# An attention and FFN layer with masked key copies replaced by zeroed key tiles, and reordered preparation

### Which function is being tuned?

```python
# B = 4 batches, S = 512 tokens, D = 128, H = 16 heads of HD = 8; heads(x): (b, s, D) -> (b, h, s, HD)
q, k, v = heads(hs @ Wq.T + bq), heads(hs @ Wk.T + bk), heads(hs @ Wv.T + bv)
eq, ek = heads(hs @ Weq.T + beq), heads(hs @ Wek.T + bek)
decay = exp(-0.1 * abs(pos[:, None] - pos[None, :]))
attn = softmax((q @ k.T + 0.5 * (eq @ ek.T) * decay) / sqrt(HD))
a, p = sigmoid(hs @ amp_w.T + amp_b), tanh(hs @ ph_w.T + ph_b) * pi      # one of each for a head and token
sup = einsum('bhsd,hod->bhso', v, mix_w) + mix_b
mixed = v + 0.3 * a * cos(p) * sup + 0.3 * a * sin(p) * roll(sup, 1, axis=-1)
ctx = attn @ mixed
x = layernorm(hs + layernorm(hs + ctx @ Wo.T + bo) * ln_g + ln_b)
x = layernorm(x + (fp8(x / s_in) @ fp8(kernel / s_k) * (s_in * s_k) in bf16) + bias)
```

### What was edited?

The stack rows are ordered by kind (48 entangled, then 48 plain), and the key stacks hold, beside the two faces, a middle region for diagonal tiles. Key factors are set to zero for the first tile of one face and the last of the other, and the entangled rows of the middle region are zero. So each score row of tiles is one or two matmuls over the stack, the entangled products contract over the 48 entangled rows, and Kd with both its copies is gone. The plain projections are split without faces; scale factors go into the weights, which are now reordered on the chip. Each part is stored to scratch once, scratch has room for two batches, and a group takes 15 loads. Batch 1 is prepared ahead of the heads, and batches 2 and 3 one piece in each of groups 1 to 8. All value products come before the first scores, mixing is moved up in part, the quantization has two steps fewer, ending steps stand in earlier slots, and the loop is written out. `Rm` becomes a ring of nine heads. Waits that only this needs are changed with it.

```diff
+KE = TERMS * HD
+KR = 2 * KE
 MP = 3
 SUP, DECAY, ENT, EPS = 0.3, 0.1, 0.5, 1e-5
 SCALE = 1.0 / math.sqrt(HD)
 NEG = -3.0e38
 
 
-GROUPS = ((0, 3), (3 * R, 2), (5 * R, 1))
+GROUPS = ()
+SLOTS = ((0, 3, (0, 0)), (3, 2, (1, 0)), (5, 1, (2, 0)))
...
-        Kd = sb("Kd", [P, 2, 2, S], bf16)
-        fixed_all = sb("fixed", [P, NT * (S + P)])
-        R_all = sb("R_sb", [P, 2, NT * (S + P)])
-        Rm = sb("Rm", [P, 2, GH, NT, P])
+        PLAIN_AT = GH * S
+        FACE = PLAIN_AT + GH * S // 2
+        KW = FACE + GH * S
+        Kst = sb("Kst", [P, NG * KW + 2 * FACE - KW], bf16)
+        face_tile = lambda f, j, t: (FACE // P) * f + NT * j + t
+        plain_tile = lambda j, t: PLAIN_AT // P + 2 * j + t - 1
...
+        fixed_all = sheet[:, 0:NT * S]
+        fixed_diag = fixed_all.rearrange("p (t n) -> p t n", t=NT)[:, :, 0:P]
+        window = lambda t: sheet[:, PITCH * t:PITCH * t + S]
+        scored = lambda i, t: sheet[:, REACH + (i * NT + t) * S:REACH + (i * NT + t + 1) * S]
+        scored_diag = [sheet[:, REACH + i * NT * S:REACH + i * NT * S + NT * STEP]
+                       .rearrange("p (t n) -> p t n", t=NT)[:, :, 0:P] for i in range(2)]
...
+        PIECES_AT = {4 * b - 7 + k: (b, k) for b in range(2, B) for k in range(4)}
+
+        def rm_slot(b, c, j):
+
+            return (4 * (4 * b + c) + j + RING - 1) % RING
...
-                sp.dma_start(scratch[b, k % 2, k // 2].rearrange("f p r h n -> (r h) (f p) n"),
-                             what.rearrange("p f a n -> p (f a) n")).then_inc(s, 16)
+
+                if b >= 2:
+                    for g in range(NG):
+                        sp.wait_ge(stacks_in[g], loaded(b - 2))
+                to = rows_of[b % 2, k % 2]
+                for f in range(faces(b, k).start, faces(b, k).stop):
+                    e = 2 if k < 2 else f if k % 2 else 1 - f
+                    sp.dma_start(to[e].rearrange("t r h n -> (r h) t n"), what[:, f, :, :]).then_inc(s, 16)
...
-                heads = slice(4 * (g % 2), 4 * (g % 2) + 4)
-                for row, n in GROUPS:
-                    for f in range(2):
-                        rows = lambda st_: st_[row:row + n * R, g, f, :, :].rearrange("p j n -> p (j n)")
-                        keys = scratch[bb, 1, g // 2, f, 0:n, :, heads, :].rearrange("a r h n -> r a (h n)")
-                        queries = scratch[bb, 0, g // 2, f, 3 - n, :, heads, :].rearrange("r h n -> r (h n)")
-                        sp.dma_start(rows(Kst), keys).then_inc(stacks_in[g], 16)
-                        sp.dma_start(rows(Qst), queries.unsqueeze(1).broadcast_to([R, n, GH * S]))\
-                            .then_inc(stacks_in[g], 16)
...
+                heads = slice(GH * g, GH * g + GH)
+                for side in (1, 0):
+                    for first, n, position in SLOTS:
+                        slots = slice(position[side], position[side] + n)
+                        for kind in range(2):
+                            rows = slice(KE * kind + HD * first, KE * kind + HD * (first + n))
+                            if side == 0:
+                                dst = Qst[rows, g, :, :, :].rearrange("p f j n -> p f (j n)")
+                            else:
+                                dst = both_faces(rows, g)
+                            if kind == 0:
+                                src = rows_of[b % 2, side, 0:2, slots, :, heads, :].rearrange("f t r h n -> (t r) f (h n)")
+                            else:
+                                src = rows_of[b % 2, side, 2, slots, :, heads, :].rearrange("t r h n -> (t r) (h n)")
+                                src = src.unsqueeze(1).broadcast_to([HD * n, 2, GH * S])
+                            sp.dma_start(dst, src).then_inc(stacks_in[g], 16)
+                        if side == 1:
+                            sp.dma_start(stack(rows, g)[:, PLAIN_AT:FACE].rearrange("p (h n) -> p h n", h=GH),
+                                         rows_of[b % 2, 1, 2, slots, :, heads, P:S - P].rearrange("t r h n -> (t r) h n"))\
+                                .then_inc(stacks_in[g], 16)
...
+            for G in range(B * NG):
...
+                ready = PIECES_AT.get(G - 1)
+                late = ready is not None and ready[1] == 2
+                if ready is not None and not late:
+                    store_parts(*ready)
+                if G + 3 < B * NG:
+                    load_stacks(G + 3)
+                if late:
...
-                    hold(pe, stacks_in[g], (LOADS * 16) * b + (LOADS * 16) * (1 + c // NG))
-                hold(pe, ek_alone_ready, 16 * b + (4 * c + j + 1))
+                    hold(pe, stacks_in[g], loaded(b + c // NG))
                 hold(pe, fixed_ready, 16 * b + (4 * c + j))
                 for t in range(NT):
+                    f = 1 if t == NT - 1 else 0
                     tile = slice(t * P, t * P + P)
-                    e = mm(EB[:, tile], Qst[0:KR, g, 0, j, tile], Kd[0:KR, j % 2, 1, tile], start=True, stop=True)
+                    e = mm(EB[:, tile], Qst[0:KE, g, f, j, tile], keys(slice(0, KE), g, face_tile(f, j, t)),
+                           start=True, stop=True)
                 e.then_inc(e_ready, 1)
 
             def scores(b, c, j, t):
@@ -375,15 +479,22 @@
 
                 hold(pe, r_ready, 64 * b + (16 * c + i - (1 if i in (1, 15) else 2)))
                 bank = score_bank(i)
+                by_tile = bank[:, :].rearrange("p (b n) -> p b n", n=P)
+                rows = slice(0, KR)
+                below = lambda first, n, to, step=1: mm(by_tile[:, to:to + n, :], Qst[rows, g, 0, j, tile],
+                                                       keys(rows, g, first, n, step), start=True, stop=True)
+                above = lambda first, n, to, step=1: mm(by_tile[:, to:to + n, :], Qst[rows, g, 1, j, tile],
+                                                       keys(rows, g, first, n, step), start=True, stop=True)
                 if t == 0:
-                    hold(pe, k_alone_ready, 16 * b + (4 * c + j + 1))
-                s = mm(bank[:, tile], Qst[0:KR, g, 0, j, tile], Kd[0:KR, j % 2, 0, tile], start=True, stop=True)
-                if t > 0:
-                    s = mm(bank[:, 0:t * P], Qst[0:KR, g, 0, j, tile], Kst[0:KR, g, 0, j, 0:t * P],
-                           start=True, stop=True)
-                if t < NT - 1:
-                    s = mm(bank[:, (t + 1) * P:S], Qst[0:KR, g, 1, j, tile],
-                           Kst[0:KR, g, 1, j, (t + 1) * P:S], start=True, stop=True)
+                    s = above(face_tile(1, j, 0), NT, 0)
+                if t == 1:
+                    below(face_tile(0, j, 0), 2, 0, plain_tile(j, 1) - face_tile(0, j, 0))
+                    s = above(face_tile(1, j, 2), 2, 2)
+                if t == 2:
+                    below(face_tile(0, j, 0), 2, 0)
+                    s = above(plain_tile(j, 2), 2, 2, face_tile(1, j, 3) - plain_tile(j, 2))
+                if t == NT - 1:
+                    s = below(face_tile(0, j, 0), NT, 0)
                 s.then_inc(s_ready, 1)
...
-            def k_alone(b, c, j):
-
-                g = c % NG
-                if j == 0:
-                    hold(act, stacks_in[g], (LOADS * 16) * b + (LOADS * 16) * (1 + c // NG))
-                hold(act, s_ready, 64 * b + (16 * c + 4 * j - 4))
-                nc.scalar.activation(Kd[0:KR, j % 2, 0, :], Kst[0:KR, g, 0, j, :], ACT.Copy, scale=km_sb[0:KR, 0:1])\
-                    .then_inc(k_alone_ready, 1)
...
+            early_plain(0, 0)
+            early_plain(0, 1)
...
+            def split(b, k, step, source=proj):
+
+              n = piece(b, k)
+              own = home(n)[:, faces(b, k), :, :]
+              if step == 0:
+                hold(pool, proj_copied, n)
+                hold(pool, parts_ready, n - 1)
+                if k >= 2:
+                    both = source.unsqueeze(1).broadcast_to([P, 2, S])
+                    nc.gpsimd.tensor_tensor(faced, both, fac_sb[k % 2][:, :, :], ALU.mult)\
+                        .then_inc(faced_ready, 1)
+                else:
+                    hold(pool, hi_ready, n)
+                    nc.gpsimd.tensor_tensor(faced[:, 0, :], source, own[:, 0, place(k, 0), :], ALU.subtract)\
+                        .then_inc(left_ready, 1)
+                    hold(pool, left_ready, n)
+                    pool.sem_inc(faced_ready, 1)
+              if step == 1:
+                hold(pool, hi_ready, n)
+                nc.gpsimd.tensor_tensor(faced, faced, own[:, :, place(k, 0), :], ALU.subtract)\
+                    .then_inc(left_ready, 1)
+              if step == 2:
+                hold(pool, mid_ready, n)
+                left = faced[:, 0:1 if k < 2 else 2, :]
+                nc.gpsimd.tensor_tensor(own[:, :, place(k, 2), :], left, own[:, :, place(k, 1), :], ALU.subtract)\
+                    .then_inc(parts_ready, 1)
...
+            dve.wait_ge(in_fac[0], 16)
+            early_piece(2, EB, 1, parts_early[0])
```

(147 more changed lines are left out.)

536 lines of the change are left out of this document (301 added, 235 removed).

### What does the profiler show before the change?

One profiled execution on the slowest core, in us unless ns is written; L12 is line 12 of the kernel. 1 busy time (PEld: TensorE's weight loads), 2 busy tenths in 40 slices (PEclk: granted clock), 3 DMA queues, 4 the chain that ended last, 5 costly groups with the idle time before them and its releaser, 6 DMA issues. The chain is left out here.

```text
span 472.7 us, 8372 instructions
## 1 busy us (share of the span) xinstructions
PE 324.7 (69%) x2308; PEld 179.7 (38%) x2308; DVE 370.2 (78%) x918; ACT 238.7 (50%) x405; POOL 243.1 (51%) x276
## 2 busy tenths in 40 slices
PE   2364556968896888687675778696786998869401
PEld 0163433534443445343342444343343464424100
DVE  2936999898979978888973788989977988973453
ACT  0305104757766666556362476557372775657211
POOL 4441675768765865556453385456553433522131
PEclk9755896889989999797776799888775999969955
DMA  7269690555475745360828118270636920000000
GB/s 233 75 152 222 161 190 2 127 79 128 76 146 123 137 111 94 107 98 2 183 46 175 25 62 140 78 124 0 147 55 157 172 34 2 2 3 0 22 0 22
DMA packets 31240, 43.93 MB, mean 93 GB/s; under 512 B 6618, under 2 KB 24410, under 8 KB 31194
## 3 DMA queue, kind: packets, MB, share of 16 engines
q1 hardware_dynamic: 29570, 43.12, 42.6%
q10 hardware_dynamic: 1632, 0.39, 0.5%
HBM read 29.40 MB, written 13.63 MB: 91 GB/s over the span
## 5 line engine op out<-in xcount | busy, mean ns | idle before, releaser
L595 ACT ACTIVATE PT<-ST 128x512 f32<-128x512 f32 x248 | 144.5, 595 | 129.1 <-PE ST L413 104.2
L978 DVE CUSTOM_DVE_ANT_0 R_sb<-SB,fixed 128x512 f32<-128x512 f32 x256 | 169.3, 684 | 34.0 <-PE SB L382 13.4
L716 POOL TENSOR_TENSOR Rm<-R_sb,mx 128x512 f32<-128x512 f32 x64 | 66.8, 1047 | 53.6 <-PE ST L413 32.7
L408 PE MATMUL ST<-id_sb,Rm 128*128 128x128 f32 x248 | 78.2, 315 | 2.5 <-ACT PT L595 1.5
L380 PE MATMUL SB<-Kd,Qst 96*128 96x128 bf16 x256 | 61.3, 239 | 24.2 <-DVE mx L978 22.8
L424 PE MATMUL CB<-PT,Vst 128*32 128x512 f32 x512 | 77.6, 682 | 0.4 <-ACT PT L595 0.4
L961 DVE TENSOR_SCALAR Kd<-Kst,km_sb 96x512 bf16<-96x512 bf16 x64 | 63.5, 991 | 1.7 <-DMA Qst<-stacks 1.7
L380 PEld LDWEIGHTS SB<-Kd,Qst 96*128 96x128 bf16 x256 | 26.7, 105 | 87.5 <-DVE mx L978 67.8
L366 PE MATMUL EB<-Kd,Qst 96*128 96x128 bf16 x256 | 28.5, 241 | 44.5 <-DVE Kd L961 42.8
L382 PE MATMUL SB<-Kst,Qst 96*128 96x128 bf16 (+2 forms) x192 | 57.7, 301 | 0.0
L385 PE MATMUL SB<-Kst,Qst 96*128 96x384 bf16 (+2 forms) x192 | 57.7, 301 | 0.0
(11 more groups left out here) (144 smaller groups left out, 494.8 us busy)
## 6 DMA issues: line engine op xcount, KB each, us to landing
stacks<-parts SPq DMA_DIRECT2D x14, 768.0 KB, 4.1
Kst<-stacks SPq DMA_DIRECT2D x32, 192.0 KB, 4.9
Qst<-stacks SPq DMA_DIRECT2D x32, 192.0 KB, 5.1
Kst<-stacks SPq DMA_DIRECT2D x32, 128.0 KB, 5.4
Qst<-stacks SPq DMA_DIRECT2D x32, 128.0 KB, 5.4
Kst<-stacks SPq DMA_DIRECT2D x32, 64.0 KB, 5.2
Qst<-stacks SPq DMA_DIRECT2D x32, 64.0 KB, 5.2
stacks<-R_sb SPq DMA_DIRECT2D x2, 768.0 KB, 3.7
```

The lines of the kernel that those rows point to most:

```text
L408: s = mm(bank[:, tile], Rm[:, c % 2, j, t, :], id_sb[:, :], start=True, stop=True, is_transpose=True)
L595: nc.scalar.activation(PT[:, t % 2, j, :], turned_bank(b, c, 4 * t + j)[:, :], ACT.Exp).then_inc(exp_ready, 1)
L716: nc.gpsimd.tensor_tensor(Rm[:, g % 2, j, :, :], scored_diag[j % 2], m, ALU.subtract).then_inc(rm_ready, 1)
L978: v.tensor_tensor_reduce(out=scored[j % 2][:, t, :], in0=score_bank(4 * j + t)[:, :], in1=fixed[:, t, :], scale=1.0, scalar=NEG, op0=ALU.a ...
```

### What were the times without the change?

| | before |
|---|---|
| time, median of 3 runs | 473.22 us (471.69 to 474.79) |
| profiled execution, own time / span | 474.72 / 472.7 us |
| PE busy / VectorE busy | 324.7 us (69%) / 370.2 us (78%) |
| ScalarE busy / GpSimd busy | 238.7 us (50%) / 243.1 us (51%) |
| mean granted TensorE clock | 0.833 of full speed |
| DMA moved | 43.93 MB |

### What was expected?

VectorE set the heads' pace before; afterwards TensorE, the busier engine, was to bind at 87% busy. 473.2 - 54 + 4 - 4 = 419, with a little gain from less sharing 417 us, 8 times in 10 within 398 to 438.

### What happened to the run time?

New time over old: 0.8783, so faster.

The changed kernel takes 419.19 us (median of 4 runs, 414.06 to 422.32), against 474.0 us for the kernel before over the same runs: 54.8 us less. The ratio of the two is 0.8783 with a 95% interval of 0.8691 to 0.8876; it is taken from the executions in the faster of two states in which these kernels run, for the changed one those of 414.06 and 418.01 us, and so makes some 58 us. Its profiled execution took 414.06 us, with a span of 412.3 us.

A forecast was written before the change was run, and what follows sets the result against it.

The forecast's parts named there:

- the copies cost 59 us on the path: From 67 to 414 us, VectorE loses 59 masked key copies, 59.0 us; the stretch gets 54 us shorter with TensorE busier.
- sharing between VectorE and GpSimd is worth a little: Whole kernel: less sharing between the two engines brings a little gain, from 419 to 417 us.
- the busier engine then binds: From 67 to 414 us, TensorE at about 255 us becomes busier than VectorE at 237.6; at 87% busy it needs 293 us.
- preparation costs 4 us: Before the first completion at 42.84 us, batch 1's keys and all value products come first: 4 us added.
- the end gains 4 us: Behind the heads, the chain ending at 468.81 us loses two quantizing steps and gets batch 2's ending sooner: 4 us less.
- The way to slower, late stack loads: Last 13 groups each wait some 5 us more for 15 loads: about 482 us; slower by over 1% had chance 0.04.

### Why the size was right, and where its steps were not

**What made the kernel 55 us faster.** Before, VectorE set the pace of the heads: 296.65 us busy in a stretch of 347 us. The change lightens that stage from two sides. It drops VectorE's 64 masked key copies (63.5 us, 991 ns each), and it gives GpSimd less splitting (94.9 us of operations become 53.4), which had held up these copies and other instructions of VectorE. Each side alone takes about the same off the kernel before: leaving the copies out took it from about 474 to 439.4 us (ratio 0.9288), and keeping them but narrowing GpSimd's splitting operations to an eighth took it to 441.5 us (0.9275), with the copies at 479 ns and VectorE busy for 46 us less. Both together reached 425.9 us (0.8989), not the 406 us that a plain sum would give. Writing out the loop over batches 1 and 2 is a separate 12 us (0.9747). Both copies (VectorE's and ScalarE's) out and the loop written out gave 428.4 us (0.9048) of the whole change's 0.8783, so these carry some 45 of the 58 us that the ratio makes.

**Where the rest lies.** The copies and the rest of the change act in different groups of four heads. Groups 8 and 12 took 36.1 and 32.6 us before; there the former batch's quantizing and additions are bunched on VectorE, busy for 27.3 us in each. Leaving VectorE's copies out changed nothing in these two (37.5 and 33.1 us), but took the other 13 groups behind group 0 from 280.7 to 250.0 us, as low as the changed kernel's 256.3. The changed kernel brought groups 8 and 12 down to 22.4 and 20.2 us, 26.1 us in all or half of what groups 1 to 15 gained. Writing out the loop alone brought them to 31.1 and 29.3 us, narrowing the splitting alone to 31.9 and 27.8 us. That the fewer and earlier steps of the ending do the rest is likely, but no run has them alone.

**That the copies cost 59 us on the path: wrong in size.** The prediction took all 59.0 us off VectorE's time and 54 us off the stretch for it. The stretch, groups 1 to 15, did shrink by 50.4 us, and the two busy times came out as forecast: VectorE 235.5 us (forecast 237.6), TensorE 259.1 us (about 255), TensorE busy for 86% (87%). But the copies' removal alone is worth 34 us; the rest came from what the prediction named and gave no time in the stretch: the loop's turns (12 us), GpSimd's splitting and the ending's steps in groups 8 and 12. That the sum held is in part luck.

**That sharing between VectorE and GpSimd is worth a little: wrong.** The prediction gave it 2 us. The price was in the trace of the kernel before, in the least, median and longest duration of the copies (ns):

```profile
L961 DVE TENSOR_SCALAR Kd<-Kst,km_sb x64: 334/519/2452, 40.9 to 408.8; 96x512 bf16<-96x512 bf16 x64
```

The 17 copies that met no two-input operation of GpSimd took 0.35 us at most. Beside a long one a copy looked like this:

```profile
313.31 2.37 POOL L699 TENSOR_TENSOR faced<-proj,facq_sb 128x1024 f32<-128x1024 f32 x1 [4.61 <-ACT proj L564]
313.53 0.08 DVE L978 DVE_READ_ACCUMULATOR2_ANT mx<- 128x1 f32 x1
313.53 2.29 DVE L961 TENSOR_SCALAR Kd<-Kst,km_sb 96x512 bf16<-96x512 bf16 x1
```

The copy starts 0.22 us after GpSimd's operation and ends 0.14 us after it, at 2.29 us. The completions, which read their scores from PSUM, never took over 0.695 us in any of these traces. The Trainium skill, page "SBUF — State Buffer", section "Who interferes with whom", states that the two engines share a port pair that is held for a whole instruction and blocks the other, and counts the two-port modes of `tensor_scalar` among the operations that take it. The trace agrees: the copy waits the GpSimd operation out. At least half of the copies' 63.5 us was such waiting, as the 30.7 us that they took beside narrow operations show.

**That the busier engine then binds: half shown.** The copies put back into the changed kernel, waited for by TensorE, left it at 417.7 us. VectorE's busy time rose by 24 us and its idle time ahead of the completions fell by 23 us. So VectorE no longer sets the pace, as predicted. That TensorE's own work does is not shown: with the columns of the matmuls that make the contexts halved, its busy time fell by 12 us and the kernel's by only 7 to 9 us, while the granted clock fell from 0.882 to 0.836. And 51 us of added GpSimd operations made the changed kernel 17 to 22 us slower (436.4 us) with VectorE's busy time all but unchanged (305.0 against 302.6 us). So no engine's busy time alone explains the pace. The ring of hand-overs (completion on VectorE, diagonal and maxima on GpSimd, transposed scores on TensorE, exponential on ScalarE) may set it, but that is not shown, nor which member costs most.

**That preparation costs 4 us: right to the first completion, missed behind it.** It came 4.1 us later (46.9 against 42.8 us). But group 0 then took 13.2 us instead of 24.1 (VectorE busy for 12.3 us instead of 23.3), since value products, their placing and the copies no longer stand between its heads. The prediction had begun its stretch at 67 us and gave these 10.9 us no term.

**That the end gains 4 us: right.** It lost 3.2 us, 55.6 to 52.4.

**The way to slower, late stack loads: did not happen.** TensorE waited 3.0 us for them ahead of the entangled products.

**TensorE's clock** was no term. In groups 1 to 15 it was granted 0.93 instead of 0.87. How much of the gain that is was not measured apart.

### What carries over to other kernels?

When an engine binds, look at the spread of one instruction's durations: an operation that takes 0.34 us alone and 2.3 us at times is telling of another engine, and relieving that one can give as much as deleting the operation. Removing a cost and shortening it are not two gains: time each alone and both together on the same kernel, and also put the cost back into the finished one, since a cost worth 34 us in one schedule was worth nothing measurable in the other. Cut the heads' stretch into its repeats before you average over it: two groups of sixteen held half of the gain here, and the copies played no part in them. After the busiest engine is relieved, a busy share of 86% on the next does not say that this engine is the limit.

### What did the runs show of the hardware that had not been expected?

Narrowing 42 GpSimd operations in a kernel bound by VectorE gave 34 us of 474, as much as deleting 64 VectorE instructions, and shortened VectorE's busy time by 46.4 us, of which the 64 copies were 32.8. A hardware loop of two iterations on five engines cost 12 us over the same code written out, while only two stalls of 3.73 and 3.12 us stood in VectorE's timeline at one of its turns. Halving the columns of TensorE's widest group went with a granted clock of 0.836 instead of 0.882, and its remaining matmuls took longer (transposes 326 instead of 312 ns).
